# Second half of a 32-tile one-hot row table moved from VectorE to ScalarE, with two sums moved later

## What was changed

ScalarE computes the rows 16 to 31 of `in_row` as max(0, 1 - |row - ramp|): 16 `Abs` activations of 128x128, each with the row number as its bias, and one `Relu` over all 128x2048 of them, ahead of `xh(3)` and of unit 2's silu. VectorE makes only the first half of the table. In PE's order the 32 inverting matmuls come after one quarter of `g1(3)` instead of after two. `give(0)` moves behind the making of `sources` and the two remainders of unit 2.

```diff
--- before.py
+++ after.py
@@ -933,6 +933,7 @@
         s_rank = sem("s_rank")
         s_pos = sem("s_pos")
         s_in_tile, s_in_row, s_inverse = sem("s_in_tile"), sem("s_in_row"), sem("s_inverse")
+        s_to_row, s_off, s_in_row_late = sem("s_to_row"), sem("s_off"), sem("s_in_row_late")
         s_source = sem("s_source")
         s_raw1, s_raw2 = [keep["s_raw1"], sem("s_raw1_odd")], [keep["s_raw2"], sem("s_raw2_odd")]
         s_w1h, s_w1l, s_w2h, s_w2l = (keep[k] for k in ("s_w1h", "s_w1l", "s_w2h", "s_w2l"))
@@ -1117,6 +1118,12 @@
             shared_unit(1)
             act.wait_ge(s_ro, GAP)
             act.activation(col2[:], col2[:], ACT.Tanh, scale=0.25).then_inc(s_soft, 1)
+            act.wait_ge(s_to_row, 1)
+            for t in range(K_TOP * TILES // 2, K_TOP * TILES):
+                act.activation(in_row[:, t, :], RAMP, ACT.Abs, bias=to_row[:, t:t + 1], scale=-1.0).then_inc(s_off, 1)
+            act.wait_ge(s_off, K_TOP * TILES // 2)
+            late = in_row[:, K_TOP * TILES // 2:K_TOP * TILES, :]
+            act.activation(late, late, ACT.Relu, bias=1.0, scale=-1.0).then_inc(s_in_row_late, 1)
             for u in range(2, FIRST):
                 if u + 1 < FIRST:
                     xh(u + 1)
@@ -1226,16 +1233,16 @@
             g2(0, (1,))
             g1(2)
             g2(1)
-            g1(3, (0, 1))
+            g1(3, (0,))
             for i in range(K_TOP * TILES):
                 if i % (K_TOP * TILES // 2) == 0:
                     pe.wait_ge(s_in_tile, i * 2 // (K_TOP * TILES) + 1)
-                    pe.wait_ge(s_in_row, i * 2 // (K_TOP * TILES) + 1)
+                    pe.wait_ge(s_in_row_late if i else s_in_row, 1)
                 mm = pe.matmul(RB[:, INVERSE:INVERSE + 2 * SLOT_TILES], in_row[:, i, :],
                                in_tile[:, i].rearrange("p v a -> p (v a)"),
                                start=(i == 0), stop=(i == K_TOP * TILES - 1))
             mm.then_inc(s_inverse, 1)
-            g1(3, (2, 3))
+            g1(3, (1, 2, 3))
             g2(2)
             transposes(FIRST)
             g2(FIRST - 1, (0,))
@@ -1412,7 +1419,9 @@
             issue(dve.tensor_scalar(pos_tile[:], places_of, 7, None, ALU.logical_shift_right))
             step(dve.tensor_scalar(pos_row[:], places_of, P - 1, None, ALU.bitwise_and))
             issue(dve.tensor_copy(to_tile[:], pos_tile[:]))
-            step(dve.tensor_copy(to_row[:], pos_row[:]))
+            dve.tensor_copy(to_row[:], pos_row[:]).then_inc(s_to_row, 1)
+            dve.wait_ge(s_to_row, 1)
+            dve.wait_ge(s_ro, done[0])
             n = K_TOP * TILES
             h1l(1, 0)
             h1l(1, 1)
@@ -1426,8 +1435,9 @@
                 dve.tensor_tensor(in_tile[:, i, 1, :], in_tile[:, i, 1, :],
                                   RAMP[:, i.start + 1:i.stop + 1].unsqueeze(2).broadcast_to([P, n // 2, SLOT_TILES]), ALU.mult
                                   ).then_inc(s_in_tile, 1)
-                dve.tensor_tensor(in_row[:, i, :], to_row[:, i].unsqueeze(2).broadcast_to([P, n // 2, P]),
-                                  RAMP.unsqueeze(1).broadcast_to([P, n // 2, P]), ALU.is_equal).then_inc(s_in_row, 1)
+                if part == 0:
+                    dve.tensor_tensor(in_row[:, i, :], to_row[:, i].unsqueeze(2).broadcast_to([P, n // 2, P]),
+                                      RAMP.unsqueeze(1).broadcast_to([P, n // 2, P]), ALU.is_equal).then_inc(s_in_row, 1)
 
             step(dve.tensor_tensor(cmp[:, 0:FULL, :], full_end.unsqueeze(1).broadcast_to([P, FULL, E]),
                                    RAMP[:, 0:FULL].unsqueeze(2).broadcast_to([P, FULL, E]), ALU.is_le))
@@ -1446,9 +1456,6 @@
             step(dve.tensor_scalar(slot_f[:], slot_f[:], float(E - 1), None, ALU.min))
             dve.tensor_copy(slot_e[:], slot_f[:]).then_inc(s_pos, 1)
 
-            dve.wait_ge(keep["s_rows_d"], 16 * PAIRS)
-            give(0)
-
             dve.wait_ge(s_inverse, 1)
             held_row, held_tile = (RB[:, INVERSE + i * SLOT_TILES:INVERSE + (i + 1) * SLOT_TILES] for i in range(2))
             issue(dve.tensor_scalar(place_f[:], held_tile, 1.0, float(DUMP - P), ALU.is_ge, ALU.mult))
@@ -1461,6 +1468,8 @@
             dve.tensor_tensor(sources[:], source_f[:], wrap_f[:], ALU.add).then_inc(s_source, 1)
             h1l(2, 0)
             h1l(2, 1)
+            dve.wait_ge(keep["s_rows_d"], 16 * PAIRS)
+            give(0)
             give(1)
             h1l(3, 0)
             h1l(3, 1)
```

## The computation

```python
logits = jax.nn.relu(xf @ Wr1 + br1) @ Wr2 + br2
gates = jax.nn.softmax(logits, axis=-1)
tg, ti = jax.lax.top_k(gates, K)            # K = 2 of E = 8
tg = jax.nn.softmax(tg / K, axis=-1)
out = jax.nn.silu(xf @ Ws1 + bs1) @ Ws2 + bs2        # the shared expert
for e in range(E):
    h = jax.nn.silu(xf @ We1[e] + be1[e]) @ We2[e] + be2[e]
    w = jnp.sum(tg * (ti == e), axis=-1)
    out = out + w[:, None] * h
```

## The kernel as it stood

| what | before |
| --- | --- |
| median of 3 runs | 461.12 us (460.84 to 462.58) |
| the profiled execution's own time | 460.53 us |
| its span in the profile | 458.7 us, mean granted clock 0.991 |
| PE busy | 435.8 us (95%) |
| DVE busy | 369.8 us (81%) |
| ACT busy | 310.1 us (68%) |
| POOL busy | 189.9 us (41%) |
| DMA | 83.08 MB, mean 181 GB/s |

### Profiler output for the unedited kernel

The page is one execution under the profiler, slowest core; times in us unless marked ns, Lnnn a source line. Parts: engine busy times, 40 slices in busy tenths (PEclk is TensorE's granted clock), DMA queues, the critical chain, the costliest instruction groups (busy, mean ns, idle before and its releaser), DMA issues.

```text
span 458.7 us, 9107 instructions
## 1 busy us (share of the span) xinstructions
PE 435.8 (95%) x3445; PEld 393.4 (86%) x3445; DVE 369.8 (81%) x524; ACT 310.1 (68%) x577; POOL 189.9 (41%) x124
## 2 busy tenths in 40 slices
PE   8898979989999799999999999999999999999995
PEld 4775637447899799999999999999999999999995
DVE  4863974773689699799989979998997999885997
ACT  7763142554944668687977868797786879786475
POOL 3021899760000315583554556365485634231000
PEclk9999999989999899999999999999999999999999
DMA  8616601111000777577768858876785877203805
GB/s 285 223 51 193 250 4 46 46 46 47 1 1 2 293 275 251 193 269 275 271 219 249 302 181 266 286 268 220 239 299 189 271 280 249 104 35 106 274 2 183
DMA packets 28225, 83.08 MB, mean 181 GB/s; under 512 B 3525, under 2 KB 18446, under 8 KB 21398
## 3 DMA queue, kind: packets, MB, share of 16 engines
q1 hardware_dynamic: 24006, 71.49, 45.4%
q0 software_dynamic: 3744, 10.23, 6.0%
q10 hardware_dynamic: 432, 0.79, 0.5%
HBM read 72.78 MB, written 9.31 MB: 179 GB/s over the span
## 4 chain that ended last, share of the span: by engine, by line
PE 61%; DVE 8%; issue 2%; DMA 2%; ACT 1%; POOL 0%; DVEq 0%; POOLq 0%
PE psum L1197 29%; PE psum L1182 24%; PE psum L1175 4%; PE psum L1177 2%; PE psum L1211 2%; DMA xs<-rows_d,sources 2%; DVE odd L1429 1%; DVE h_lo L1309 1%; DVE scratch L1292 0%; DVE w L1269 0%; ACT h_hi L1085 0%; DVE odd L1426 0%; DVE odd L1423 0%; DVE x_split L1284 0%; POOL xs L1021 0%
## 5 line engine op out<-in xcount | busy, mean ns | idle before, releaser
L1021 POOL DMA_INDIRECT xs<-rows_d,sources x39 | 66.9, 1715 | 82.6 <-PE psum L1211 42.3
L1028 POOL DMA_INDIRECT ys_d<-y,places x39 | 65.9, 1691 | 83.7 <-DVE y L1325 77.0
L1197 PE MATMUL psum<-w,h_hi 128*128 128x256 f32 x464 | 83.7, 284 | 3.1 <-DVE h_lo L1309 3.1
L1182 PE MATMUL psum<-x_split,w 128*128 128x256 f32 x576 | 71.4, 283 | 3.6 <-issue 2.3
L1197 PEld LDWEIGHTS psum<-w,h_hi 128*128 128x128 f32 x464 | 71.4, 191 | 3.5 <-issue 3.5
L1309 DVE TENSOR_TENSOR h_lo<-scratch,h_hi 128x1024 fp32r<-128x1024 f32 (+1 forms) x64 | 68.3, 1072 | 7.5 <-ACT h_hi L1085 5.9
L1182 PEld LDWEIGHTS psum<-x_split,w 128*128 128x128 f32 x576 | 69.2, 188 | 5.2 <-issue 3.0
L1197 PE MATMUL psum<-w,h_lo 128*128 128x256 f32 x232 | 65.0, 280 | 0.0
L1197 PE MATMUL psum<-w_hi,h_hi 128*128 128x256 f32 x208 | 59.8, 287 | 0.0
L1197 PE MATMUL psum<-w_hi,h_lo 128*128 128x256 f32 x208 | 58.8, 283 | 0.0
L1197 PE MATMUL psum<-w_lo,h_hi 128*128 128x256 f32 x208 | 58.8, 283 | 0.0
(11 more groups left out here) (219 smaller groups left out, 914.8 us busy)
## 6 DMA issues: line engine op xcount, KB each, us to landing
raw<-in_W_dram SPq DMA_DIRECT2D x28, 1024.0 KB, 5.2
odd<-in_W_dram SPq DMA_DIRECT2D x24, 1024.0 KB, 5.2
image<-in_x_dram SPq DMA_DIRECT2D x6, 768.0 KB, 7.2
rows_d<-hrow SPq DMA_DIRECT2D x4, 512.0 KB, 2.9
raw<-ys_d SPq DMA_DIRECT2D x8, 256.0 KB, 4.7
odd<-ys_d SPq DMA_DIRECT2D x8, 256.0 KB, 6.5
image<-in_x_dram SPq DMA_DIRECT2D x4, 384.0 KB, 6.9
b_rows<-in_b_dram SPq DMA_DIRECT2D x1, 1152.0 KB
```

Of the source, the lines that this page charges most:

```text
L1021: pool.indirect_dma_start(xs[:, u % 2, j, :], None, rows_d, bass.IndirectOffsetOnAxis(ap=sources[:, tile:tile + 1].bitcast(U32), axis=0)). ...
L1028: pool.indirect_dma_start(ys_d, bass.IndirectOffsetOnAxis(ap=places[:, tile:tile + 1].bitcast(U32), axis=0), y[:, u % 2, j, :], None).then ...
L1182: mm = pe.matmul(to, w[wpar][:, c, i], x_split[:, par, part, c, :], start=(n == 0 and c == 0), stop=(n == 2 and c == 1))
L1197: mm = pe.matmul(RB[:, 0:M] if last and j else G2[par][:, j * M:(j + 1) * M], h[:, par, ic, j * P:(j + 1) * P], w[wpar][:, ic, :], start=( ...
```

## Expected

The prediction took PE to bound the kernel from unit 4 on, whose start hangs on VectorE's chain and the gather. The gather landing 1.8 to 2.4 us earlier gave 461.1 - 2.1 = 459.0 us, range 457.6 to 461.2.

## On the chip

Faster: a run takes 0.71% less time than it did.

| what | before | changed |
| --- | --- | --- |
| median | 461.13 us (5 runs, 460.84 to 462.58) | 457.50 us (5 runs, 457.33 to 459.32) |
| ratio, 95% interval | | 0.9929 [0.9904, 0.9953] |
| profiled execution, its own time | 460.53 us | 459.32 us |
| its span, mean granted clock | 458.7 us, 0.991 | 457.5 us, 0.990 |
| DVE busy | 369.8 us | 367.7 us |

The kernel became faster by 0.7%. The profiled execution of the changed kernel is the slowest of its five, and its sort ended 1.2 us later than that of the kernel before, although the code ahead of it is the same. So positions are compared as distances from the end of `to_row` (the table's input, made at the end of the sort), at 135.30 us before and 136.48 us after.

A forecast was written before the change was run, and what follows sets the result against it.

The forecast's parts named there:

- From unit 4 on the kernel is bound by PE, and what is won before passes through.: From unit 4 to the end: PE waits only 2.4 us on issue after 182 us, so earlier gains reach the end.
- The two gains don't add: Before unit 4: the wait for unit 2's remainder shrinks about 2 us, but PE then waits longer for the gather.
- sources comes 2.8 - 0.4 = 2.4 us earlier: VectorE's chain loses 2.2 us of table and 0.6 us of `give(0)`, less some 0.4 us that `xl(3)` is held back.
- The term of ScalarE's price: ScalarE's 16 `Abs` at 0.27 us and `Relu` near 1.92 us delay `xh(3)`, holding `xl(3)` back some 0.4 us.
- the strongest way to slower: ScalarE needs new tables or 0.5 us per `Abs`, ending 3 to 4 us later: 462.5 us; slower by over 0.5%, chance 0.10.
- The gather's 7.9 us is shared with the weight loads, so it lands 1.8 to 2.4 us earlier.: Ahead of unit 4: the gather moves with `sources`, 2.4 us earlier, or the weight loads after `slot_e`, 1.8 us earlier.

The follow-up runs named there:

- the first experiments: Changed kernel with sum put back, 458.44 us; both table halves on VectorE, 458.84; unit 5's weights held, 457.72; kernel before with fillers, 460.96.
- the later ones: Changed kernel with PE's old order put back, 457.26 us; changed kernel with the weight loads of units 4 and 5 all held, 462.89 us.

## Review

### Why the prediction was right

The prediction was 459.0 us (457.6 to 461.2), a gain of 2.1 us; the kernel took 457.50 us, 0.1 us below that range, against 461.13 us before, ratio 0.9929 [0.9904, 0.9953]. Direction and mechanism held. Two terms of the sum were mis-sized, and as their errors nearly cancel, it is partly luck that the forecast came so near.

**The main cause.** The kernel is faster because PE starts unit 4, the first unit of sorted rows, sooner. PE can start unit 4 only when the gather has brought its rows, and the gather waits for `sources`, which VectorE makes from the table of rows. The change brings the start of unit 4 2.45 us closer to the end of `to_row`, the input of that table (24.07 instead of 26.52 us), and what follows is as long as before (296.9 us in both profiles). With VectorE making both halves of the table again and all else as changed, that stretch was 25.16 us: ScalarE's half is worth about 1.1 us, the later sum of unit 0 (`give(0)`) about 1.4 us. With the sum alone put back it was 25.27 us, by which the sum is worth 1.2 us. Each is read from one profile, and two kernels with the same issue times differed by 0.4 us in it, so the split is known to about that.

**"From unit 4 on the kernel is bound by PE, and what is won before passes through."** Right for the change: PE waited 2.4 us on issue after 182 us in both kernels, and the time from unit 4's start to the end was the same. It is no rule beyond that: in two variants of the changed kernel, one with unit 5's weights held back and one with PE's old order, unit 4 started 0.7 and 0.4 us sooner still, and the rest was 0.9 and 0.6 us longer.

**"The two gains don't add: PE's shorter wait before g2(2) is hidden by the gather."** Right, and the point at which one could have gone wrong. PE's idle of 3.1 us before `g2(2)`, unit 2's second product, fell to 1.7 us (about 2 us off it was forecast, 1.4 us came, as the moved sum now ends that wait), and the half clock (1.2 GHz) that had followed it vanished. But with 24 filler matmuls that filled the same idle in the kernel before, and kept the clock full, the time was 460.96 us against 460.27 us (ratio 1.002, interval 0.9989 to 1.0052). PE then waited 2.1 instead of 0.8 us for the rows.

**"sources comes 2.8 - 0.4 = 2.4 us earlier."** The term of ScalarE's price was mis-sized. The 16 `Abs` came every 0.30 us instead of the forecast 0.27 us, 0.5 us in sum, and `xh(3)`, the split that stands behind them in ScalarE's queue, came later for it, so that VectorE waited 0.7 us and not 0.4 us. `sources` came 1.95 us earlier, and `slot_e`, which releases the weight loads, 1.35 us and not 1.8 us. The rows at hand would have given more than 0.27 us: from 0.42 us for each of two 256-wide activations and 1.92 us for a 2048-wide one, a 128-wide one is estimated at 0.31 us. ScalarE took no table load among `Tanh`, `Abs`, `Relu` and silu (its last one ahead of them began at 123.9 us), which takes the strongest way to slower away.

**"The gather's 7.9 us is shared with the weight loads, so it lands 1.8 to 2.4 us earlier."** The sharing is right, the upper bound fell short: unit 4 started 2.45 us earlier. The step let the gather move with `sources` or with the loads, but not get faster itself. The second tile's rows took 7.4 instead of 7.9 us from issue to landing. The sum of unit 0 stood between `slot_e`, which releases the weights, and `sources`, which releases the gather; with it gone the gather follows `slot_e` by 1.3 instead of 1.9 us. In the three kernels with 1.3 us and all four weight loads beside it the tile took 7.0 to 7.4 us, in the three with 1.9 us 7.9 to 8.0 us. With unit 5's weights held back it took 6.8 us, with all weights held back 4.8 us. That less weight traffic is ahead of the gather is what these times suggest. The two errors nearly cancel: `sources` came 0.45 us less early than forecast, and the gather was 0.5 us shorter.

The Trainium skill says in "DMA: Bandwidth & Descriptors", section "Queues, rings and completion order", that each DMA engine takes turns between the queues that have work for it. The trace agrees so far as it can show it: the gather was slowed by loads of another queue, from 4.8 to 6.8 to 8.0 us, and yet landed before the last of them.

**What the earlier inverse on PE gave.** Nothing. With PE's old order put back alone, `sources` came at the same distance from `to_row` (14.17 against 14.19 us) and the kernel took 457.26 us.

**The rest of the measured difference.** The medians differ by 3.6 us, the profiles' stretch by 2.45 us. The kernel before ran again 31 times beside the first experiments, from 458.36 to 462.35 us with a median of 460.27 us, and 17 times beside the later ones, median 460.03 us. Its first median of 461.13 us lies high in that scatter; from the later two the changed kernel's 457.50 us is 2.8 and 2.5 us away. The ratio's interval, a gain of 2.2 to 4.4 us, has the 2.45 us in it. That the remaining 1.2 us is a matter of the draw fits these numbers, and no run isolates it.

### What to carry to other kernels

Where two results of one chain release two transfers on the same DMA engines, the distance between the releases is a price of its own: 0.6 us of work moved from between them was worth about twice that here (1.2 to 1.4 us). An idle engine can be given a detour of three times the cost (6.7 us on ScalarE for 2.2 us of VectorE), but what stands behind it in its queue decides how much of the gain is left. And a wait or a slow clock that ends ahead of another wait is worth nothing until that other one is gone. Before building on such a wait, fill it with work that nothing needs, as the 24 matmuls did here, and see whether the time moves.

### What the runs showed of the hardware

**The clock before the sort scatters a kernel's time.** The code ahead of the sort is the same in all eight profiles, yet `to_row` ended anywhere from 132.9 to 136.6 us. TensorE's granted clock tells most of it. The windows view of PE (stretch, length, PE busy, granted clock, DMA share, GB/s) for the changed kernel, and then for the one with unit 5's weights held, shows slices below full clock in the first and none in the second:

```profile
60.00:80.00 20.00, 17.61 (x60) 0.91 0.08 27
80.00:95.00 15.00, 14.05 (x39) 1.00 0.10 35
95.00:105.00 10.00, 8.91 (x30) 0.83 0.15 52
```

```profile
60.00:80.00 20.00, 17.61 (x64) 1.00 0.08 27
80.00:95.00 15.00, 14.05 (x39) 1.00 0.10 35
95.00:105.00 10.00, 8.90 (x36) 1.00 0.15 52
```

With no fall from the full 2.4 GHz `to_row` ended at 132.9 and 133.8 us, with one at 134.7 to 135.3 us, with two at 136.5 to 136.6 us. So up to 3.7 us, 0.8% of the time, is decided ahead of the change, and a median of few runs carries part of it: the first five of the kernel before lay 0.9 us above its next 31. A distance from a mark behind the scatter, as `to_row`, is not touched by it.

**The same idle did not always cost the clock.** PE's 1.7 us ahead of `g2(2)` and 1.0 us ahead of unit 4 were followed by full clock in the changed kernel. With the sum put back the waits were 1.7 us and then 2.2 us, the second followed by half clock (1.2 GHz), and from unit 4's start to the end the execution took 1.5 us longer. In the kernel before with the fillers a wait of 2.1 us at the same place was followed by full clock. With all weights held, half clock followed the 5.6 us wait from 164 to 170 us: unit 4's first product took 8.6 instead of 5.4 us, which is why that kernel, at 462.89 us, took longer than was expected of it.

**Small activations.** A 128x128 `Abs` with a per-partition bias took 387 ns by itself and 0.29 to 0.30 us in a row of 16 (4.80 us in all); 128x2048 in bf16 took 1.91 us, against 1.92 us for the fp32 copy of that size. The Trainium skill, "ScalarE: Activation LUTs", section "What ACT_TABLE_LOAD costs", gives 280 ns + 0.833 ns an element for such an activation and an overlap of about 93 ns between neighbours. For 128 columns that makes an estimate of 0.387 us by itself and 0.294 us each in a row, and the trace agrees. Its section "Table sets: the hidden batching unit" has `abs` and `relu` in every set, and the trace agrees, with no load in that stretch.
